# A new order of the instruction streams of a two-sample graph network kernel, with new PSUM banks and without two stretches of filler products

## What was changed

All five instruction lists are reordered, every intermediate product gets another PSUM bank, and the `released` waits are rewritten for those banks (most go). The two `keep_busy` calls behind the start are dropped. No helper's body changes. The diff, cut to the parts around the start, the middle and the tail:

```diff
@@ sync @@
             stack(0, 0, 1)
+            stack(0, 1, 2)
             load_range()
-            stack(0, 1, 2)
@@ gpsimd @@
             inverse_deviation(0, 0, 0)
-            add_bias2(0)
             query_cols(0)
             row_terms2(1)
+            low_part(0, 0)
             mask_arguments2(1, 0)
             mask_arguments2(1, 1)
-            low_part(0, 0)
             stack(0, 0, 2)
@@ scalar @@
             exp_att2(1, 0)
+            copy_v(0)
             exp_att2(1, 1)
@@ vector @@
             rest(0, 1)
             middle_part(0, 1)
-            bound_scores(3)
             rest(0, 0)
+            middle_part(0, 0)
+            low_part(0, 1)
             arguments2(1, 0)
             arguments2(1, 1)
             arguments2(1, 2)
             arguments2(1, 3)
             mask_arguments2(1, 2)
             mask_arguments2(1, 3)
-            middle_part(0, 0)
-            low_part(0, 1)
             bound_scores(4)
             load_range()
+            head_masks()
             normalise2(1, 0)
             normalise2(1, 1)
...
@@ tensor, start @@
             begin()
+            spread_attention()
+            pe.wait_ge(W1_loaded, 16)
             hidden1(0, 0)
             hidden1(0, 1)
-            spread_attention()
-            released("out1_ready", 0, 2, 1)
+            spread_params()
+            node_scores1(0)
             hidden1(1, 0)
...
@@ tensor, middle, as it stands after @@
+            bound_products(3)
+            transpose_x1(0, 0)
+            transpose_x1(0, 1)
+            project_qk(0, 1)
+            released("h2_copied", 1, 2, 2)
+            project_qk(0, 0)
+            pe.wait_ge(bound_step, 6)
+            rows_of_terms2(1, 1)
+            released("rest_ready", 0, 2, 1)
+            rows_of_terms2(1, 0)
+            released("rest_ready", 0, 2, 2)
+            bound_products(4)
+            project_v(0)
+            transpose_out2(1)
-            keep_busy(44, side("gat2_0", 1))
             attend2(1, 0, 0)
             attend2(1, 0, 1)
             pe.wait_ge(bound_step, 8)
             attend2(1, 1, 0)
             attend2(1, 1, 1)
             load_range()
             row_scores(0)
             scores(0, 0)
...
@@ tensor, tail @@
             feed_out(1, 0)
-            released("y2_ready", 1, 3, 1)
-            keep_busy(9, side("y1T_1", 1))
             transpose_y1(1, 1)
```

More of the change, by code:

```diff
@@ L555, in _ @@
             set_identity()
+            set_values(0)
             set_ones()
-            set_values(0)
+            finish_gat1(0, 0)
             set_values(1)
             set_shift_rows()
-            finish_gat1(0, 0)
             mask_arguments2(0, 0)
@@ L577, in _ @@
             residual1(0, 0)
+            add_bias2(0)
             inverse_deviation(0, 1, 0)
@@ L584, in _ @@
             inverse_deviation(0, 1, 2)
+            inverse_deviation(0, 2, 0)
             affine1(0, 1, 0)
             affine1(0, 1, 1)
-            inverse_deviation(0, 2, 0)
+            add_bias2(1)
             affine1(0, 2, 0)
+            inverse_deviation(0, 2, 1)
+            inverse_deviation(1, 1, 0)
             affine1(0, 2, 1)
-            inverse_deviation(0, 2, 1)
             inverse_deviation(0, 3, 0)
-            inverse_deviation(1, 1, 0)
+            affine1(1, 0, 0)
             inverse_deviation(0, 3, 1)
-            inverse_deviation(0, 2, 2)
-            affine1(1, 0, 0)
             affine1(1, 0, 1)
-            inverse_deviation(0, 3, 2)
             inverse_deviation(1, 1, 1)
             inverse_deviation(1, 1, 2)
+            inverse_deviation(0, 2, 2)
             affine1(1, 1, 0)
+            affine1(1, 2, 0)
+            affine1(1, 1, 1)
+            affine1(1, 2, 1)
             inverse_deviation(1, 2, 0)
[L602 to L605, removed]
+            inverse_deviation(0, 3, 2)
             inverse_deviation(1, 2, 1)
             inverse_deviation(1, 2, 2)
+            inverse_deviation(1, 3, 0)
             inverse_deviation(1, 3, 1)
@@ L762, in _ @@
             relu_out1(0, 1)
+            factors1(0)
+            copy_h1(0, 0)
+            keep_rows()
             relu_out1(1, 0)
-            copy_h1(0, 0)
-            factors1(0)
             copy_h1(0, 1)
@@ L775, in _ @@
             positive1(0, 2)
+            positive1(0, 3)
             elu_twice1(0, 1, 0)
-            positive1(0, 3)
             elu_twice1(0, 1, 1)
+            copy_h1(1, 0)
+            copy_h1(1, 1)
             factors1(1)
-            copy_h1(1, 0)
-            keep_occupied()
             relu_out2(0)
-            copy_h1(1, 1)
             copy_h2(0, 0)
+            copy_h1(1, 2)
             copy_h2(0, 1)
-            copy_h1(1, 2)
             copy_h1(1, 3)
@@ L791, in _ @@
             low_branch2(0, 3)
-            positive1(1, 0)
             exp_att2(0, 0)
-            positive1(1, 1)
-            elu_twice1(1, 0, 0)
             exp_att2(0, 1)
-            elu_twice1(1, 0, 1)
             exp_att2(0, 2)
             exp_att2(0, 3)
+            positive1(1, 0)
+            elu_twice1(1, 0, 0)
+            positive1(1, 1)
             positive1(1, 2)
             positive1(1, 3)
+            elu_twice1(1, 0, 1)
             elu_twice1(1, 1, 0)
+            elu_twice2(0, 0, 0)
             elu_twice1(1, 1, 1)
             positive2(0, 0)
-            elu_twice2(0, 0, 0)
+            positive2(0, 1)
             elu_twice2(0, 0, 1)
             elu_twice2(0, 1, 0)
-            positive2(0, 1)
             elu_twice2(0, 1, 1)
+            keep_occupied()
             relu_out2(1)
+            copy_x1T(0)
             copy_h2(1, 0)
             copy_h2(1, 1)
-            copy_x1T(0)
             high_part(0, 1)
-            copy_v(0)
             high_part(0, 0)
@@ L849, in _ @@
             exp_scores(0, 12)
-            copy_v(1)
             exp_scores(0, 13)
             exp_scores(0, 14)
+            copy_v(1)
             exp_scores(0, 15)
             take_group(0, 2)
+            take_group(0, 3)
             exp_scores(1, 0)
@@ L870, in _ @@
             copy_y1T(0, 1)
+            take_group(1, 1)
             copy_y1T(0, 2)
-            take_group(1, 1)
+            relu_hid(0, 1)
             exp_scores(1, 11)
-            relu_hid(0, 1)
-            relu_hid(0, 2)
             exp_scores(1, 12)
@@ L878, in _ @@
             exp_scores(1, 14)
+            take_group(1, 2)
             exp_scores(1, 15)
-            take_group(1, 2)
             take_group(1, 3)
+            relu_hid(0, 2)
             copy_y1T(1, 0)
@@ L884, in _ @@
             copy_y1T(1, 1)
+            copy_y1T(1, 2)
             relu_hid(1, 1)
-            copy_y1T(1, 2)
             relu_hid(1, 2)
@@ L1260, in _ @@
             weights1(0, 2)
+            row_masks()
             weights1(0, 3)
-            row_flags()
+            column_masks()
             prepare_hand()
-            prepare_heads()
             normalise1(0, 0)
             normalise1(0, 1)
-            unmask_empty_rows()
             normalise1(0, 2)
             normalise1(0, 3)
+            prepare_heads()
             local_max1(1)
-            arguments1(1)
             finish_gat1(0, 1)
-            clamp1(1)
-            bound_scores(0)
             residual0(0, 0)
             residual0(0, 1)
+            arguments1(1)
+            row_flags()
+            clamp1(1)
+            unmask_empty_rows()
             weights1(1, 0)
             weights1(1, 1)
-            weights1(1, 2)
-            head_masks()
             neighbour_max(0, 0)
@@ L1292, in _ @@
             mask_arguments2(0, 3)
+            normalise1(1, 0)
+            normalise1(1, 1)
             normalise1(1, 2)
             normalise1(1, 3)
+            bound_scores(0)
             normalise2(0, 0)
+            normalise2(0, 1)
+            bound_scores(1)
             finish_gat2(0, 0, 0)
-            normalise2(0, 1)
+            finish_gat2(0, 1, 0)
             finish_gat2(0, 0, 1)
@@ L1300, in _ @@
             finish_gat2(0, 0, 2)
-            finish_gat2(0, 1, 0)
+            finish_gat2(0, 1, 1)
             residual0(1, 1)
-            finish_gat2(0, 1, 1)
+            finish_gat2(0, 1, 2)
             statistics(0, 0, 0)
-            finish_gat2(0, 1, 2)
-            bound_scores(1)
             statistics(0, 0, 1)
+            bound_scores(2)
             scale_half(0, 0, 0)
@@ L1337, in _ @@
             statistics(1, 0, 1)
+            row_maxima(0)
             scale_half(1, 0, 1)
@@ L1342, in _ @@
             query_cols(1)
+            normalise_heads(0, 0)
             mask_scores(0, 8)
@@ L1354, in _ @@
             mask_scores(0, 15)
-            normalise_heads(0, 0)
+            normalise_heads(0, 1)
             row_maxima(1)
-            normalise_heads(0, 1)
             mask_scores(1, 0)
             statistics(0, 1, 0)
+            normalise_heads(0, 2)
             mask_scores(1, 2)
@@ L1365, in _ @@
             mask_scores(1, 6)
-            normalise_heads(0, 2)
+            residual2(0, 0)
```

(163 more changed lines are left out.)

133 lines of the change are left out of this document (36 added, 97 removed), and 33 rows, old and new, of the table BANK.

## The program it belongs to

```python
# L0: two graph attention layers with residuals
out = relu(x @ mlp1_w + mlp1_b)
out = elu(gat(relu(out), None, W_fc, a_fc)) + out        # 256 wide, no mask
out = relu(out @ mlp2_w + mlp2_b)
out = relu(elu(gat(relu(out), adj, W_hand, a_hand)) + out)  # 128 wide, masked
x = layernorm(x + out)                                    # norm 0, gives x1
# gat(inp): h = inp @ W; e = leaky_relu(f1_i + f2_j); elu(softmax(e) @ h)
# L1: masked attention, 8 heads of 16
q, k, v = split(x @ w_qkv)
t = softmax(where(adj > 0, q @ k.T / 4, -1e9)) @ v
y = layernorm(x + t) * ln1_g + ln1_b                      # norm 1
y = layernorm(y + relu(y @ w1 + b1) @ w2 + b2) * ln2_g + ln2_b  # norm 2
x = layernorm(x + y)                                      # norm 3
```

## Baseline

| | |
|---|---|
| three runs | 147.3, 155.74, 155.87 us |
| span of the profiled execution, slowest core | 145.6 us (all cores 142.8 to 145.6) |
| busy: TensorE, VectorE, ScalarE, GpSimd | 122.3, 104.5, 80.2, 55.4 us |
| score products (L1639), identity products for the mask (L1637) | 24.8 and 14.5 us |
| mask additions on VectorE (L1197) | 18 of 1.22 us |
| `head_masks` (L968), once, on VectorE | 1.2 us |

### One profiled run, no edit

How to read it: one execution, slowest core, us unless ns; L and a number is a source line. 1 busy time by engine, 2 the same in 40 slices (tenths; PEclk the granted TensorE clock), 3 DMA queues, 4 the chain that set the end, 5 groups by cost and what they waited for, 6 DMA issues and landing times.

```text
span 145.6 us, 2742 instructions; the slowest of 8 cores (142.8 to 145.6 us)
## 1 busy us (share of the span) xinstructions
PE 122.3 (84%) x930; PEld 86.7 (60%) x930; DVE 104.5 (72%) x299; ACT 80.2 (55%) x140; POOL 55.4 (38%) x102
## 2 busy tenths in 40 slices
PE   7979999999999986887681989999989999984500
PEld 7448758896788982657481755665655757433300
DVE  0045486659979779597948419899899789888782
ACT  4321332673439983247725599978699778722200
POOL 7992000210006330493550403040251472778772
PEclk9995599999999999999998699999999999999855
DMA  3999600000000000007340000286000000010011
GB/s 107 224 288 281 219 5 0 2 0 0 0 0 5 2 0 0 0 0 199 94 129 22 5 0 0 56 224 157 7 0 0 5 0 0 5 54 18 2 36 36
DMA packets 6081, 7.93 MB, mean 55 GB/s; under 512 B 689, under 2 KB 5169, under 8 KB 5810
## 3 DMA queue, kind: packets, MB, share of 16 engines
q1 hardware_dynamic: 5458, 6.82, 16.7%
q0 software_dynamic: 192, 0.52, 1.4%
q10 hardware_dynamic: 416, 0.40, 1.2%
HBM read 4.07 MB, written 0.52 MB: 32 GB/s over the span
## 4 chain that ended last, share of the span: by engine, by line
DVE 17%; PE 15%; POOL 9%; issue 8%; DMA 3%; ACT 3%; SPq 1%; POOLq 1%; DVEq 0%
PE sc L1639 5%; DVE probs L1197 5%; PE side L1652 4%; POOL rstd L514 4%; DMA Ks<-att 3%; DVE stat L1142 3%; PE sc L1637 2%; ACT probs L721 2%; POOL var L509 2%; DVE y1n L1153 2%; DVE mv L1146 1%; PE side L1606 1%; DVE attn L1175 1%; DVE low L1029 1%; PE side L1444 1%
## 5 line engine op out<-in xcount | busy, mean ns | idle before, releaser
L1639 PE MATMUL sc<-Qs,Ks 99*128 99x256 bf16 x128 | 24.8, 282 | 0.9 <-ACT probs L721 0.6
L1197 DVE TENSOR_TENSOR probs<-sc,neg_heads 128x1024 f32<-128x1024 f32 x18 | 21.4, 1220 | 4.4 <-PE sc L1639 4.4
L721 ACT ACTIVATE probs<-probs 128x1024 f32<-128x1024 f32 x18 | 18.8, 1056 | 4.0 <-DVE probs L1197 3.9
L1637 PE MATMUL sc<-neg_heads,ident_bf 128*128 128x256 bf16 x56 | 14.5, 294 | 3.7 <-DMA Ks<-att 3.5
L1652 PE MATMUL side<-probs,v 128*32 128x256 f32 x256 | 17.1, 385 | 0.2 <-ACT probs L721 0.2
L1639 PEld LDWEIGHTS sc<-Qs,Ks 99*128 99x128 bf16 x128 | 12.0, 101 | 7.5 <-ACT probs L721 2.2
L721 ACT ACTIVATE probs<-sc 128x1024 f32<-128x1024 f32 x14 | 13.7, 1017 | 4.1 <-PE sc L1639 4.1
L514 POOL TENSOR_TENSOR rstd<-var,minus_half 128x1 f32<-128x1 f32 (+2 forms) x20 | 13.4, 671 | 1.6
L1539 PE MATMUL side<-h,att 128*128 128x257 f32 x56 | 12.9, 381 | 0.0
L509 POOL TENSOR_SCALAR var<-mv 128x1 f32<-128x1 f32 (+2 forms) x20 | 4.9, 246 | 20.5 <-DVE mv L1146 20.1
L459 POOL TENSOR_TENSOR pos<-pos,neg 128x512 f32<-128x512 f32 x3 | 4.0, 1318 | 20.1 <-ACT neg L653 20.1
(11 more groups left out here) (201 smaller groups left out, 259.5 us busy)
## 6 DMA issues: line engine op xcount, KB each, us to landing
Ks<-att SPq DMA_DIRECT2D x10, 128.0 KB, 2.7
Qs<-att SPq DMA_DIRECT2D x10, 128.0 KB, 3.4
probs<-in_adj_cols_dram SPq DMA_DIRECT2D x1, 1024.0 KB, 9.2
probs<-in_adj_rows_dram SPq DMA_DIRECT2D x1, 1024.0 KB, 12.2
xT<-in_x_cols_dram SPq DMA_DIRECT2D x2, 256.0 KB, 5.1
x_nat<-in_x_dram SPq DMA_DIRECT2D x2, 256.0 KB, 11.4
Wfc<-in_L_gnn_W_fc_dram ACTq DMA_DIRECT2D x1, 256.0 KB, 5.6
Qs<-att POOLq DMA_DIRECT2D x2, 128.0 KB, 4.1
```

What stands on the lines that cost most here:

```text
L721: nc.scalar.activation(probs[:, u % 2, e, :], src, ACT.Exp, scale=SCALE).then_inc(S["probs_ready"][s], 1)
L1197: nc.vector.tensor_tensor(probs[:, u % 2, e, :].rearrange("p (j i) -> p j i", i=HN), keys_of(sc[k % 2][:, :, :]), neg_heads[:, :, h * HN:( ...
L1637: nc.tensor.matmul(dst[:, j, :], ident_bf[:, :], neg_heads[:, j, queries], start=True, stop=False)
L1639: last = nc.tensor.matmul(dst[:, j, :], Ks[s][:, g * GH + e, j * P:(j + 1) * P], Qs[s][:, g * GH + e, queries], start=not on_tensor(s, k), ...
```

## Measured

The kernel now needs 7.7% more time.

The kernel became slower. Five runs of the kernel after took 157.87 to 161.21 us, median 160.01; five of the kernel before, beside them, 147.3 to 156.72, median 155.74. The ratio of the comparison is 1.0768, with an interval of 1.0608 to 1.0927. It rests on one single time of 147.3 us of the kernel before, and 14 later runs of that kernel took 152.8 to 160.6 (median 156.1), since in most executions some cores of either kernel are granted a lower clock; so the ratio of the medians, 160.01 / 155.74 = 1.027, is the more careful figure.

What follows compares the result with a forecast made beforehand. New limit: the second attention of sample 1, ending at 76.5 to 77 us. Gains of 2.5, 1.3, 0.5 and 0.5 less 1 us make 3.8 off 147.3, or 143.5; predicted 144 us, between 141 and 152.

Steps and rivals of the forecast that it cites:

- copies and masks meet closer in the heads: Head stage: a loss set at 1 us, together with `head_masks` (1.2 us) standing ahead of sample 1's normalisation.
- shorter waits: Heads and tail: shorter lists of waits may give 0.5 us.
- from 10 to 50 us: First half: TensorE is never idle there, so a new order can gain little.
- The middle: Before the score steps: earlier `q` parts end the 3.47 us DMA wait; score steps start 2.5 us earlier.
- the low clock: Ahead of the score steps: the pause goes, and with it most of the low clock, worth 1.3 us.
- The strongest way to the other side: Second attention: without 44 fillers the clock falls, 4.3 us up to doubles; with late normalisation the kernel takes 149 us.
- The start: Kernel start: VectorE's preparation can begin before the first hidden products, which may give 0.5 us.

## Review

### Why the prediction was wrong

The main cause of the loss is the order of the head stage (the stretch from first to last score product) in the lists of all four compute engines together. With only the lists and PSUM banks from the first score product on put back to those of before, that stretch fell from 49.8 to 45.4 us at full clock, and the kernel took 154.39 us instead of 160.01. The median span of cores with a mean granted clock of 0.90 or more (the core median below) was 143.6 us before and 150.4 after, 6.8 us more; with those lists put back it was 144.9, 5.5 us less. The stage itself accounts for 4.4 of the 5.5; the core median has a noise of about 1 us.

**The step that failed: "copies and masks meet closer in the heads", which together with `head_masks` was set at 1 us, beside a gain of 0.5 us for shorter waits.** The head stage cost 4.0 us more on core 2, and 5.4 us against the one core that ran the order of before at full clock throughout (44.4 against 49.8). The prediction read the removed waits as something that can only free TensorE, and did not read the new neighbours in its list. The two halves of most products with `v` (16 products, about 1 us each) used to have a score step between them. Joined, they are 32 products that hold TensorE for 1.93 us. At the turn from sample 0 to sample 1 ScalarE sat 2.41 us behind such a block, since its copy of the sums had moved ahead of its next exponential, and TensorE then waited 1.56 us for that exponential. Over the stage TensorE waited 5.4 us for ScalarE and VectorE instead of 1.0, with the same work. In the kernel before, joining the halves alone raised the core median from 143.6 to 146.0 us and the head stage at full clock from 44.4 to 47.0. It is not all: splitting them alone in the kernel after gave nothing (core median 151.1, head stage 49.6 to 50.5, TensorE's waits for the two engines again over 5 us). That ScalarE's copies of the sums stand where they suit joined halves is my reading of it, not shown by a run of its own; ScalarE waited 4.9 us for products with `v` after, and 1.5 us with the four lists of before put back. Which of the moved entries of ScalarE and VectorE carry the rest was not taken apart.

**The step that was missing: GpSimd's fills.** The prediction saw little to gain or lose from 10 to 50 us, as TensorE is never idle there, and said nothing of the one-line move that puts GpSimd's wait for the first attention ahead of its fills of `v` and of the shift rows. The fills of the shift rows, 1.8 us each, used to end at 11.8 us and now run from 34 to 41 us on core 2, beside VectorE's preparation of the second attention. VectorE's four row-mask products took 3.99 us beside them and 1.13 without. With the fills alone put back, the stretch from the second node scores (those of sample 1) to the first neighbour maximum was 9.3 us instead of 12.2 on all eight cores, and the core median fell from 150.4 to 148.4 us. The Trainium skill, page "SBUF — State Buffer", section "Who interferes with whom", states that GpSimd and VectorE share one pair of ports, that a copy or a scalar product of VectorE in a two-port mode needs it, and that whoever issues first holds it for its whole instruction. The trace agrees: the product of 128x4, 1.53 us instead of 0.17, ends at 39.32 us, and the fill beside it at 39.30.

**The middle: the wait went as forecast, the low clock only moved.** The prediction said that making `q`'s middle and low parts ahead of sample 1's score arguments would end the 3.47 us wait for the last stacked part, that the second attention of sample 1 would be the new limit, and that the score steps would start 2.5 us earlier and at full clock. The wait ended on all cores. (It was put down to VectorE alone. On core 2 before, the low part was ready at 72.96 us and the last transfer was issued at 74.79 only, behind two other transfers and the reading of a range flag, which the change also puts behind it; no run separates the two.) From sample 1's last neighbour maximum to the first score product took 16.4 us on core 2 before and 13.3 after (all cores: 14.9 to 16.4 before, 13.3 to 14.6 after). But the low clock, whose end was set at 1.3 us of gain, did not end: on six of the eight cores of the profile after, the slowest among them, the granted clock was 0.50 for 3.4 us inside that attention. With the middle of after and the head stage and tail, the start and GpSimd's fills all put back, the core median was 143.1 us, as the kernel before had in the same group of runs: the middle was no gain for the whole kernel that can be read.

**The strongest way to the other side was half right.** It said that without the 44 filler products the clock falls ahead of the second attention, up to doubling its 4.3 us (the time of 30 of its 32 products), and gave 149 us. The clock did fall there. In the six profiles with the middle of after, the attention took 6.5 to 7.9 us with a stretch at 0.50 on 35 of 48 cores, and 5.4 us at full clock (6.0 at 0.81) without one; in the three profiles with the middle of before, fillers included, this was so on 1 of 24 cores. That is 1.1 to 2.5 us on such a core at full clock. It is not the main cause: cores 2 and 3 of the profile after had a granted clock of 1.00 there and still lost 4 us in the head stage. No run put the fillers back alone, so that their absence lets the clock fall is not shown.

**The start: half a microsecond of gain was forecast; it is a gain on some cores and a loss on others.** In the kernel after, five cores reached the second node scores at 25.6 to 27.6 us (before 27.4 to 29.0) and three at 28.3, 31.0 and 33.1. Two of these three ran the four first hidden products at half speed, in 3.8 us. In the four profiles with TensorE's new start, 16 of 32 cores ran them in 3.4 to 3.8 us; in the three of the kernel before and its variants, none of 24 took over 2.9; in the two with TensorE's old start put into the kernel after, 3 of 16 took 3.5 to 3.8. Putting those first products back alone made the kernel after slower (162.31 us, core median 152.4), so they are no main cause of the loss.

**The base and the range.** The forecast was taken off 147.3 us, the lowest of three times; the other 18 of 19 runs of the kernel before, two of those three among them, took 152.8 to 160.6. The range of 141 to 152 was thus too low even for an unchanged kernel, and no run of the kernel after lay in it (157.87 to 161.21).

### What to carry to other kernels

When two instruction lists are compared, read every stage for which entries have become neighbours: a long block without a step that feeds the other engines can stall them all, even where no work was added, and here it could be undone only together with the lists of the other engines. Look at each wait that moves ahead of work that needed none: what stood behind it now runs in another stage, beside other engines. Where a pause goes, look on every core whether the low clock behind it went too or only moved. And on several cores, ask of a start whether the slowest core gets it, not the mean one.

### What the runs showed of the hardware

A fill by GpSimd of only three partitions (3x2048 float32, 1.8 us) stretched a VectorE product of 128x4 from 0.17 to 1.5 us and four of 128x512 bf16 from 1.13 to 3.99 us. At a granted clock of 0.81 the head stage of the new order took 55.9 us, and 56.9 on three cores that had another 3.4 us at 0.50 in it; with the lists of before it took 51.0, where full-clock cores had 49.8 against 45.4. The clock of 0.81 did not come by whole dies: in the profile after, cores 0 and 1 had it in the head stage while cores 2 and 3 had 1.00. A granted clock of 0.50 for 3.4 us inside the second attention of sample 1 came on some cores of an execution and not on others with the same list: with GpSimd's fills put back, on six of eight, and the attention took 6.7 to 7.1 us on these and 5.4 on the other two. And cores of one execution left the same warm-up differently: the first spread product took 1.09 us on six cores and 2.04 to 2.07 on two, in the profile after, with idle times of 0 to 0.9 us ahead of it that do not sort them: core 7 had none and was slow, core 1 had none and was not, core 2 had 0.86 and was not slow yet.
